# A three-layer graph-attention kernel: own orders for its first iteration and its tail, and the bias shift summed in another PSUM bank

### Which function is being tuned?

```python
def _L0_gnn_ref(x, adj, attn_w, attn_b, W1, b1, W2, b2, g1, beta1, g2, beta2):
    mask = adj + eye > 0
    for l in range(3):
        si, sj = x @ attn_w[l, :d], x @ attn_w[l, d:]
        scores = leaky_relu(si[:, :, None] + sj[:, None, :] + attn_b[l], 0.2)
        attn = softmax(where(mask, scores, -inf), axis=-1)
        agg = einsum('bij,bjd->bid', attn, x)
        h = layernorm(x + agg, g1[l], beta1[l])
        ff = gelu(h @ W1[l] + b1[l]) @ W2[l] + b2[l]      # 256 -> 1024 -> 256
        x = layernorm(h + ff, g2[l], beta2[l])
    return x
out = layernorm_without_parameters(x + _L0_gnn_ref(x, adj, ...))
```

### What does the change do?

- SyncE loads x before the attention weights, W1 of all layers earlier, and rows that iteration 0 does not read later; four small parameters move to ScalarE's queue.
- The products of W1 with beta1 go to the first part of `f2_bank` in place of `f1_bank[0]`.
- Ahead of the first iteration only groups 0 and (in part) 1 and 2 are prepared; a function `first` on TensorE, ScalarE and VectorE replaces iteration 0 and holds the rest in an order of its own. The low part of W2 of layer 0 is made by VectorE, not GpSimd. The activation table of gelu is loaded by a one-element call.
- The last projection signals after each graph; VectorE's tail runs by graph, applies (z - mean) * g2 and then * rstd + (x + beta2); GpSimd makes x + beta2 and the rstd of each graph; ScalarE and the store go by graph.

```diff
@@ SyncE, loads @@
+            load_x(0)
             row(attn_row[:, 0, :], attn_w[0].partition_broadcast(P), s_attn_p)
-            load_x(0)
-            row(attn_b_row[:], attn_b.partition_broadcast(P), s_attn_p)
...
-                row(g1_col[:], g1.rearrange("l (k p) -> p l k", p=P), s_col)
...
             load_x(2)
             load_w2(0)
+            load_w1(1)
             load_adj(2)
-            load_w1(1)
-            load_x(3)
             load_w1(2)
...
@@ TensorE @@
-                        mm = pe.matmul(f1_bank[0][:, l * FC + c:l * FC + c + 1], w1_stage[l][:, k, c * P:(c + 1) * P],
+                        mm = pe.matmul(f2_bank[:, 0, l * FC + c:l * FC + c + 1], w1_stage[l][:, k, c * P:(c + 1) * P],
...
-            shift_through_w1(0, range(FC // 2))
+            shift_through_w1(0)
             for g in range(G):
                 aggregate(0, g)
-            shift_through_w1(0, range(FC // 2, FC))
+            scores(2)
             shift_through_w1(1)
             n_transposes(0)
-            scores(2)
-            p_transposes(1)
             shift_through_w1(2)
-            for g in range(G):
-                aggregate(1, g)
-            scores(3)
-            pe.wait_ge(s_b1, 1)
+            pe.wait_ge(s_whi, 1)
             pe.wait_ge(s_w1lo, KD)
-            pe.wait_ge(s_w2lo, 1)
-            pe.wait_ge(s_whi, 2)
+
+            def first():
+                hidden(0, 0)
+                p_transposes(1)
+                hidden(0, 1)
+                hidden(0, 2)
+                hidden(0, 3)
+                for g in range(G):
+                    aggregate(1, g)
+                pe.wait_ge(s_whi, 2)
+                pe.wait_ge(s_w2lo, 1)
+                pe.wait_ge(s_b1, 1)
+                project(0, 0)
+                hidden(0, 4)
+                scores(3)
+                project(0, 1)
+                hidden(0, 5)
+                project(0, 2)
+                n_transposes(1)
+                hidden(0, 6)
+                project(0, 3)
+                p_transposes(2)
+                hidden(0, 7)
+                project(0, 4)
+                for g in range(G):
+                    aggregate(2, g)
+                scores(4)
...
+                if t % R == R - 1:
+                    mm.then_inc(s_half, 1)
@@ ScalarE @@
+            store_mask(2)
+            leaky(2)
             n_high(0)
-            store_mask(2)
-            p_high(1)
-            leaky(2)
-            store_mask(3)
+            act.wait_ge(s_warm, 1)
+            act.activation(warm[:], warm[:], ACT.Gelu)
             act.wait_ge(s_b1, 1)
+
+            def first():
+                gelu(0, 0)
+                g_high(0, 0)
+                p_high(1)
+                gelu(0, 1)
+                g_high(0, 1)
+                gelu(0, 2)
+                g_high(0, 2)
+                exps(2)
+                x_high(2)
+                gelu(0, 3)
+                g_high(0, 3)
+                normalise1(1)
+                store_mask(3)
+                gelu(0, 4)
+                g_high(0, 4)
+                n_high(1)
+                gelu(0, 5)
+                g_high(0, 5)
+                leaky(3)
+                p_high(2)
+                gelu(0, 6)
+                g_high(0, 6)
+                split_w1_high(1)
+                exps(3)
+                gelu(0, 7)
+                g_high(0, 7)
+                store_mask(4)
+                x_high(3)
@@ VectorE @@
+            def split_w2_low(l):
+                dve.wait_ge(s_whi, 2 * l + 2)
+                dve.tensor_tensor(w2_lo[:, l, :, :], w2_stage[l], w2_hi[:, l, :, :], ALU.subtract).then_inc(s_w2lo, 1)
...
-            make_mask(2)
+            node_dots(2, 1)
+            node_dots(2, 0)
+            row_bias(2)
             residual(0, 0)
             residual(0, 1)
             layer_norm1_stats(0)
             denominator(1)
-            node_dots(2, 1)
-            node_dots(2, 0)
-            row_bias(2)
-            n_low(0)
+            make_mask(2)
             row_max(2)
             negative_max(2)
-            p_low(1)
-            make_mask(3)
+            split_w2_low(0)
+            n_low(0)
...
+            def first():
+                gl(0, 0)
+                p_low(1)
+                gl(0, 1)
+                gl(0, 2)
+                residual(1, 0)
+                residual(1, 1)
+                layer_norm1_stats(1)
+                gl(0, 3)
+                make_mask(3)
+                node_dots(3, 1)
+                node_dots(3, 0)
+                row_bias(3)
+                denominator(2)
+                gl(0, 4)
+                n_low(1)
+                row_max(3)
+                negative_max(3)
+                gl(0, 5)
+                p_low(2)
+                node_dots(4, 1)
+                gl(0, 6)
+                split_w1_low(1, 0)
+                gl(0, 7)
+                residual(2, 0)
+                residual(2, 1)
+                layer_norm1_stats(2)
+                node_dots(4, 0)
+                row_bias(4)
+                make_mask(4)
+                row_max(4)
+                make_mask(5)
...
+            def last_sum(g):
+                half = slice(g * R, (g + 1) * R)
+                dve.wait_ge(s_half, g + 1)
+                dve.wait_ge(s_hb, U)
+                dve.tensor_tensor(z[:, half, :], f2_bank[:, half, :], h[:, half, :], ALU.add).then_inc(s_zt, 1)
...
+            def last_centre(g):
+                dve.wait_ge(s_mvt, g + 1)
+                for t in range(g * R, (g + 1) * R):
+                    dve.scalar_tensor_tensor(z[:, t, :], z[:, t, :], mv[1][:, t, 0:1], g2_row[:, L - 1, :],
+                                             ALU.subtract, ALU.mult).then_inc(s_qt, 1)
+
+            def last_scale(g):
+                dve.wait_ge(s_rst, g + 1)
+                dve.wait_ge(s_xt, 1)
+                dve.wait_ge(s_qt, R * (g + 1))
+                for t in range(g * R, (g + 1) * R):
+                    dve.scalar_tensor_tensor(o[:, t, :], z[:, t, :], rs[1][:, t:t + 1], o[:, t, :],
+                                             ALU.mult, ALU.add).then_inc(s_ot, 1)
...
+            last_sum(0)
+            last_sum(1)
+            last_centre(0)
+            last_scale(0)
+            last_centre(1)
+            last_scale(1)
@@ GpSimd @@
             x_low(0)
-            split_w2_low(0)
+            rstd(0, 0)
             x_low(1)
-            rstd(0, 0)
...
+            o = stage[(U - 1) % 2]
+            pool.wait_ge(s_x0[(U - 1) % 2], 16 * (PL // 2))
+            pool.tensor_tensor(o[:], o[:], across(beta2_row, L - 1), ALU.add).then_inc(s_xt, 1)
+            for g in range(G):
+                last_rstd(1, g, s_mvt, s_vet, s_rst)
+            for g in range(G):
+                last_bias(g)
```

More of the change, by code:

```diff
@@ L139, in gnn_kernel @@
         marker = sb("marker", [P, 1], F32)
+        warm = sb("warm", [P, 1], F32)
         s_bank = psum("s_bank", [P, G, N], F32)
@@ L156, in gnn_kernel @@
         s_attn_p = sem("s_attn_p")
+        s_attn_b = sem("s_attn_b")
         s_col = sem("s_col")
         s_row = sem("s_row")
+        s_row2 = sem("s_row2")
         s_w = [sem(f"s_w{i}") for i in range(2 * L)]
@@ L207, in gnn_kernel @@
         s_norm3 = sem("s_norm3")
+        s_warm = sem("s_warm")
+        s_half = sem("s_half")
+        s_zt = sem("s_zt")
+        s_bnt = sem("s_bnt")
+        s_mvt = sem("s_mvt")
+        s_vet = sem("s_vet")
+        s_rst = sem("s_rst")
+        s_xt = sem("s_xt")
+        s_qt = sem("s_qt")
+        s_ot = sem("s_ot")
+        s_bno = sem("s_bno")
+        s_mvo = sem("s_mvo")
+        s_veo = sem("s_veo")
+        s_rso = sem("s_rso")
+        s_nmo = sem("s_nmo")
+        s_lastn = sem("s_lastn")
+        s_lasto = sem("s_lasto")
         def x_home(u):
@@ L280, in _ @@
             load_w1(0)
-            with nc.allow_non_contiguous_dma(reason="a few parameters, feature on the partition"):
-                row(g1_col[:], g1.rearrange("l (k p) -> p l k", p=P), s_col)
-                row(beta1_col[:], beta1.rearrange("l (k p) -> p l k", p=P), s_col)
-                row(b1_col[:], b1.rearrange("l (c p) -> p l c", p=P), s_col)
             load_x(2)
             load_w2(0)
+            load_w1(1)
             load_adj(2)
-            load_w1(1)
-            load_x(3)
             load_w1(2)
-            load_adj(3)
             row(g1_row[:], g1.partition_broadcast(P), s_row)
@@ L294, in _ @@
             row(b2_row, b2.partition_broadcast(P), s_row)
[L295 to L299, removed]
+            load_x(3)
+            load_adj(3)
+            row(attn_row[:, 1:L, :], attn_w[1:L].partition_broadcast(P), s_row2)
+            row(g2_row[:], g2.partition_broadcast(P), s_row2)
+            row(beta2_row[:], beta2.partition_broadcast(P), s_row2)
             for l in range(1, L):
                 load_w2(l)
+            load_adj(4)
+            load_x(4)
             load_adj(5)
@@ L314, in step @@
                     store_out(u - 2)
```

(142 more changed lines are left out.)

### What did one profiled run look like?

One profiled execution on the slowest core, in us unless ns is written; L12 is line 12 of the kernel. 1 busy time (PEld: TensorE's weight loads), 2 busy tenths in 40 slices (PEclk: granted clock), 3 DMA queues, 4 the chain that ended last, 5 costly groups with the idle time before them and its releaser, 6 DMA issues.

```text
span 1313.1 us, 25784 instructions
## 1 busy us (share of the span) xinstructions
PE 1261.8 (96%) x9120; PEld 919.0 (70%) x9120; DVE 1016.7 (77%) x3322; ACT 1034.8 (79%) x1847; POOL 769.2 (59%) x621
## 2 busy tenths in 40 slices
PE   4779999999999999999999999999999999999994
PEld 4657777777777777777777777777777777777763
DVE  7569988888877777777777777777787888887655
ACT  4288888887878787888878788887889888988763
POOL 2336674655465456546545654665677677767753
PEclk9599999999999999999999999999999999999997
DMA  9612111111000000000000000001012111211112
GB/s 285 216 41 73 50 41 60 62 41 41 17 17 9 17 9 9 9 17 9 9 17 10 9 9 17 9 9 39 19 41 72 51 41 52 63 41 34 55 43 64
DMA packets 50576, 56.85 MB, mean 43 GB/s; under 512 B 6800, under 2 KB 42640, under 8 KB 50448
## 3 DMA queue, kind: packets, MB, share of 16 engines
q1 hardware_dynamic: 48144, 51.01, 12.4%
q10 hardware_dynamic: 2304, 4.20, 0.9%
HBM read 42.62 MB, written 12.58 MB: 42 GB/s over the span
## 4 chain that ended last, share of the span: by engine, by line
PE 94%; ACT 2%; DVE 2%; POOL 1%; DMA 0%; issue 0%; ACTq 0%; SPq 0%; POOLq 0%; DVEq 0%
PE f_bank L381 38%; PE f_bank L370 37%; PE xb L350 10%; PE xb L339 3%; PE xb L358 3%; PE s_bank L329 2%; PE f_bank L390 1%; DMA attn_b_row<-in_L_gnn_attn_b 0%; ACT e L473 0%; DVE bs L699 0%; POOL w_lo L902 0%; DVE junk L623 0%; ACT nrm L494 0%; POOL rs L867 0%; DVE mask L640 0%
## 5 line engine op out<-in xcount | busy, mean ns | idle before, releaser
L381 PE MATMUL f_bank<-w_hi,g_hi 128*128 128x256 bf16 x1536 | 419.0, 273 | 0.1
L381 PE MATMUL f_bank<-w_lo,g_hi 128*128 128x256 bf16 x1536 | 419.0, 273 | 0.0
L381 PE MATMUL f_bank<-w_hi,g_lo 128*128 128x256 bf16 x1536 | 418.9, 273 | 0.0
L506 ACT ACTIVATE f_bank<-f_bank,b_col 128x512 f32<-128x512 f32 x384 | 252.3, 657 | 82.3 <-PE f_bank L370 81.1
L514 ACT ACTIVATE g_hi<-f_bank 128x512 bf16<-128x512 f32 x384 | 227.5, 593 | 111.9 <-PE f_bank L381 109.3
L718 DVE TENSOR_TENSOR g_lo<-f_bank,g_hi 128x512 bf16<-128x512 f32 x384 | 260.1, 678 | 45.9 <-ACT g_hi L514 45.6
L370 PE MATMUL f_bank<-nt_hi,w_hi 128*128 128x512 f16 x768 | 292.0, 380 | 0.0
L370 PE MATMUL f_bank<-nt_lo,w_hi 128*128 128x512 f16 x768 | 291.9, 380 | 0.0
L370 PE MATMUL f_bank<-nt_hi,w_lo 128*128 128x512 f16 x768 | 291.8, 380 | 0.0
L878 POOL TENSOR_TENSOR nrm<-nrm,g_row 128x1024 f32<-128x1024 f32 x48 | 113.4, 2362 | 261.2 <-PE xb L358 261.2
L381 PEld LDWEIGHTS f_bank<-w_hi,g_hi 128*128 128x128 bf16 x1536 | 150.4, 98 | 48.4 <-issue 0.9
(11 more groups left out here) (68 smaller groups left out, 2186.5 us busy)
## 6 DMA issues: line engine op xcount, KB each, us to landing
x_store<-in_x SPq DMA_DIRECT2D x16, 512.0 KB, 4.9
stage<-in_adj SPq DMA_DIRECT2D x16, 512.0 KB, 4.0
mask<-mask_store SPq DMA_DIRECT2D x32, 256.0 KB, 2.7
stage<-in_x SPq DMA_DIRECT2D x16, 512.0 KB, 3.8
out<-stage SPq DMA_DIRECT2D x16, 512.0 KB, 2.9
x_store<-in_L_gnn_W SPq DMA_DIRECT2D x6, 1024.0 KB, 12.2
mask_store<-mask ACTq DMA_DIRECT2D x16, 256.0 KB, 3.6
g_row<-in_L_gnn_g SPq DMA_DIRECT2D x2, 384.0 KB, 12.4
```

The source lines that it names most:

```text
L381: mm = pe.matmul(f2_bank[:, t, :], a[q % 3][:, t * P:(t + 1) * P], b[:, l, c, :], start=(c == 0 and i == 0 and t % 2 == 0), stop=(c == FC ...
L506: act.activation(f1_bank[q % NB1][:], f1_bank[q % NB1][:], ACT.Gelu, bias=b1_col[:, l, c:c + 1])\
```

### How long did it take before?

| what | us |
| --- | --- |
| time, median of 3 runs | 1315.04 (1313.51 to 1316.34) |
| the profiled execution's time | 1315.15 |
| its span, first to last instruction | 1313.1 |
| TensorE matmul busy | 1261.8 (96%) |
| VectorE busy | 1016.7 (77%) |
| ScalarE busy | 1034.8 (79%) |
| GpSimd busy | 769.2 (59%) |
| TensorE busy in 0 to 80 us | 49.07 |
| TensorE busy in 90 to 140 us | 50.00 |

### What happened to the run time?

About level: a run takes 0.30% more time than it did.

The changed kernel takes 1319.70 us (median of 8 runs, 1319.02 to 1321.69) beside 1315.92 us for the kernel before (8 runs): a ratio of 1.0030, with a 95% interval of 1.0019 to 1.0041. It is slower by 0.3%. The profiled execution took 1319.02 us, its span is 1317.1 us.

The account below looks back on a forecast made before the run. TensorE was taken to run without a gap from about 94 to 1294 us, so only opening and tail could change: 1315 - 16 (opening) - 3.5 (tail) = 1295.5 us, range 1287 to 1304 us.

Parts of the forecast that it names:

- the opening: Stretch before TensorE runs without a gap: iteration 1 was to begin 16 us earlier, near 78 us in place of 94.07.
- the price of the woven first iteration: First iteration: TensorE work 25.7 us at full clock, but about 32 us on VectorE and 31 on ScalarE set its length.
- The new first product at about 45 us: Opening: first product of the first iteration at about 45 us, before 62.50, without GpSimd's 4.08 us split of W2 ahead.
- VectorE and ScalarE have about 32 and 31 us each: First iteration: these busy times, two activation table changes included, put the start of iteration 1 near 78 us, not 71.
- Everything up to the tail then shifts by that: From iteration 1 to the tail: all work comes 16 us earlier, as iteration 1 does.
- The tail: End of kernel: first scale no earlier, still behind GpSimd's 2.35 us beta2 pass; fused steps and overlapping halves save some 3.5 us.
- The way to the other side: First iteration: ScalarE and VectorE wait in turn for one bank, costing 20 us plus 4, so 1319 us; slower 0.03.

### Why was the prediction wrong?

The prediction was 1295.5 us, the measured time 1319.70 us. The main cause of the loss is the opening, which costs 8.8 us where 16 were to be gained: with the new tail alone the kernel took 1310.87 us. The step that failed is the price of the woven first iteration: the prediction took the larger of two busy sums for its length, and the start of iteration 1 for a shift of all that follows.

Two things made the 8.8 us, and each was shown by undoing it alone. The new preparation ahead of the first iteration costs 7.9 us (with the small loads back on SyncE's queue and the first bias shift in two halves again, 1311.82 us). Two places in VectorE's new list cost 5.5 us (with only these moved, 1314.17 us). A third place is ScalarE's list: with its two mask stores moved and GpSimd held back by one wait the kernel took 1317.16 us, 2.5 us less; with the stores moved alone, 1324.35 us.

With the first two undone together the kernel took 1306.50 us, 13.2 us less, and 4.4 us less than with the new tail alone: so much the rest of the new opening gains, not 16. There the first product came at 44.37 us, as predicted, but the first iteration still took 37.6 us; iteration 1 began 12.1 us earlier than before, and its fourth hidden chunk only 4.6 us earlier. Where the rest of the 16 us could be had, no run shows.

- **"The new first product at about 45 us": wrong, it was 52.36.** The prediction took the preparation of before, less GpSimd's split of W2. It overlooked that the change puts the whole bias shift of layer 0 (the products of W1 with beta1, 6.99 us) ahead of the aggregation of group 0, which before had only half of it in front, and that the small parameter loads, now on ScalarE's queue, are issued ahead of ScalarE's first mask store. That issue took 4.11 us in place of 0.34, and TensorE stood 4.7 us (0.9 before) for the exponentials behind it. Then it stood 1.7 us more for b1, which landed 22.7 us after its issue (7.8 before), so the shift could start only at 25.13 us. With these two undone (together; no run parts them) the first product came at 44.88 us: the sum of the prediction was right for a preparation that the change did not have.
- **"VectorE and ScalarE have about 32 and 31 us each", so iteration 1 near 78 us: wrong, it was 90.06.** The first iteration took 37.7 us, not 33. The sums were near: over their lists of the first iteration VectorE was busy for 33.6 us and ScalarE for 29.8. But each engine takes its list in order and waits in it, so each list ran for 49 us, to 105.6 and 103.9 us, past the start of iteration 1. The prediction took the sums as if the lists ran densely. TensorE was busy for 29.1 of the 37.7 us (priced at 25.7; the terms given add up to 25.6), and stood 8.6 us, 7.1 of them for the dots of group 3 (products of its nodes with the attention weights, which VectorE makes for the scores). VectorE made a mask ahead of these dots (3.2 us, beside a pass of GpSimd; 1.7 us elsewhere), and later held the residual of group 2 behind a gelu split that waits for ScalarE's exponentials and two table loads.
- **"Everything up to the tail then shifts by that": the step that turned a gain into a loss.** Iteration 1 did begin 4.0 us earlier than before (90.06 against 94.07). But its start was no sign that the others were done. VectorE still had the residual and statistics of group 2, two masks and a row maximum on its list, and ScalarE a store that waited for one of these masks, 7.93 us. TensorE did three chunks, then stood 9.2 us for the nodes of group 2, and its fourth chunk started 6.9 us later than before. The clock then added 1.9 us: behind the 9.2 us of idle time six matmuls took 2.56 us and the twelve after them 1.90, where they take 1.29 and 1.31 at full speed. The six ran at the lower of the two levels (1.2 in place of 2.4 GHz); the mean granted clock was 0.65 of full speed in 100 to 110 us.
- **The tail: mechanism right, size low.** That GpSimd's pass over the input (2.35 us) stands ahead of the reciprocal root, so that the first scale comes no earlier behind the last product, held to the tenth: 4.7 us in both kernels. The gain behind it was put at 3.5 us and is 4.7 by the trace, 5.3 by the runs: GpSimd's last step took 1.4 us, not 1.8, in the main because its power on two columns takes 0.70 us where four take 1.01, and from the end of the last normalisation to the end of the span it is 2.6 us, where it was 3.4 before.
- **The way to the other side** that the prediction named, woven lists that wait in turn, ending at 1319 us, had a chance of 0.03, and its time is what came. That is in part luck: it adds 4 us to the time of before and leaves out the tail's gain. It was named as one bank held in turn by transposes and aggregation; the longest stand of TensorE in the first iteration, 7.1 us, was for dots, which go to another bank. The runs show lists in order on VectorE and ScalarE, and a late start.

### What carries over to other kernels?

Do not price a woven first iteration by the busy sums of its engines: walk the lists, and for each wait ask what stands ahead of the instruction that ends it. A pipeline is ahead only when the slowest producer of the next stage is; the start of the next iteration on TensorE says nothing of that. Put a DMA issue that waits for a late producer, or one with many small pieces, on a queue whose engine has nothing else to do; and when a wait is removed, look at what the freed engine will now run beside.

### What did the runs show of the hardware?

- **VectorE and GpSimd shut each other out.** With two mask stores moved, four dots of VectorE, each reading two tiles of SBUF, took 7.15 us beside three passes of GpSimd over SBUF (2.3 to 2.5 us each), and each of the first three ended 0.3 us after the end of a pass. With one wait that keeps GpSimd back until the dots are made, they took 1.4 us and the kernel 7.2 us less (1324.35 to 1317.16 us). The Trainium skill, SBUF — State Buffer, section "SBUF: two separate sides", says that a VectorE instruction with two SBUF inputs and a GpSimd instruction that reads SBUF hold a shared pair of ports as an exclusive lock: the one that starts first has it for the whole instruction, and the other is blocked. The trace agrees: each of the first three dots ended only after a pass that had started before it, and the next dot lost again to the next pass. The other way round, GpSimd's pass that started at 45.82 us in the changed kernel took 4.06 us in place of 2.35; VectorE was making the low part of W2, from two tiles of SBUF, from 45.40 to 47.68 us.
- **Many small loads on a compute engine's queue hold that engine.** The queue of ScalarE carried 7104 packets in place of 2304, and its next issue, of one mask store, took 4.11 us in place of 0.34, with the table load that follows at 16.45 us in place of 12.63. With the loads back on SyncE's queue the issue took 0.34 us again. The Trainium skill, Perfetto Trace Analysis, section "DMA Instruction — HWDGE (DVE, Sync)", says that an issue is reported from when its waits are met until its descriptors are made, and that only then the sequencer is free for its next instruction. ScalarE's 3.8 us of delay agree with that; which of lock, descriptors or a full queue held the issue, no run here tells apart.
